# Attention probabilities transposed in 32x32 blocks by VectorE and moved between partition quadrants by DMA, with the contexts one slot later

## The chip, the core and the metric

The kernel runs on one core of a Trainium2 chip. Five engines work from queues of their own: TensorE (PE; its weight loads are shown as PEld), VectorE (DVE), ScalarE (ACT), GpSimd (POOL) and SyncE (SP), which issues the DMAs. They wait for each other through semaphores. The metric is the device time of one execution in microseconds; three runs of the kernel before gave 682.85, 683.15 and 683.16 us, median 683.15.

## The reference

Thirty-two graphs of 256 nodes with 384 features go through one masked self-attention of six heads of 64 columns, a residual and a layer norm:

```
q, k, v = heads(x @ Wq + bq), heads(x @ Wk + bk), heads(x @ Wv + bv)
scores  = q @ k.T / sqrt(64) + where(adj, 0, -9e15)
ctx     = softmax(scores) @ v            # per head, then heads side by side
y       = x + ctx @ Wf + bf
out     = (y - mean(y)) / sqrt(var(y) + 1e-5)
```

x is [32, 256, 384] in float32, adj is [32, 256, 256] and boolean.

## The kernel before, in words

One batch (graph) is the unit of work. `run` walks over slots s = 0 to 32; every engine has a function `slot` that holds its instructions of one slot, in the order written there, and no planner changes it. Slots 3 to 28 are a loop of two slots, the others are written out. T = 256 rows are J = 2 halves of 128 partitions; 384 columns are C = 3 thirds, and a third holds two heads. `par` is the parity of a batch, which picks one of two buffers.

Where full precision is wanted, a value is split into a rounded part (`_hi`, type float32r) and the rest (`_lo`), and a product is three matmuls: hi x hi, hi x lo, lo x hi (`product3`, L202).

In slot s, for batch s:
- PE (L334): `scores(s)` (L251, 36 matmuls) into six PSUM banks, `project_qk(s + 1)` and `project_v(s + 1)` (L208), `out_product(s - 1)` (L208), then for each head four 128x128 `transposes(s, h)` of the probabilities against an identity (L270), and `context(s)` (L286), which multiplies v by the transposed probabilities into `bank_c`.
- DVE (L522): `mask_scores` of each head (L460; mask, scale, and the row minimum of the negated scores), `invert` (1 / row sum, L467), `x_high(s + 2)` (rounding of the input, L448), `qk_low(s + 1)` (L478, L480), `make_mask` (L452), `ctx_low(s - 1)` (L472), and residual and layer norm of batch s - 1 (L489 to L503).
- ACT (L412): the exponentials with row sums (L369), q and k hi out of PSUM (L379, L380), v (L400), the copies of the transposed probabilities to SBUF (`copy_probsT`, L386), and the rounded contexts (`ctx_high`, L393).
- POOL (L600): the shift (bf and the bias of v through Wf) added to the residual (L585), `divide` of each head by its row sum (L591), `x_low(s + 2)` (L574), `inv_std` (L597).
- SP (L173): loads of xT and adj of batch s + 2 and of x of batch s, and the store of batch s - 2.

A queue is in order: an instruction that waits holds back all that stand behind it on its engine, DMA issues on SP included.

Of the kernel before, what the change touches and what calls it, by code (L numbers as in the profile page):

```python
# [13 lines left out]
P = 128  # L14
# [4 lines left out]
J = T // P  # L19
SCALE = 1.0 / float(np.sqrt(D))  # L20
# [5 lines left out]
LAST = B  # L26
# [5 lines left out]
def build(nc, xT, x, adj, wq, wk, wv, wf, bias_cols, bf, eye, out):  # L32
    with ExitStack() as ctx:  # L33
# [20 lines left out]
        ident = sb("ident", [P, P])  # L54
# [14 lines left out]
        q_hi, q_lo = sb("q_hi", [P, C, T], F32R), sb("q_lo", [P, C, T], F32R)  # L69
        k_hi, k_lo = sb("k_hi", [P, C, T], F32R), sb("k_lo", [P, C, T], F32R)  # L70
# [5 lines left out]
        probsT = sb("probsT", [P, HEADS, J, T])  # L76
# [10 lines left out]

# [5 lines left out]
        bcol_in, bf_in, ident_in = sem("bcol_in"), sem("bf_in"), sem("ident_in")  # L93
        xT_in, x_in, adj_arrived = sems("xT_in", 2), sems("x_in", 2), sems("adj_arrived", 2)
        stored = sems("stored", 2)
# [5 lines left out]
        s_mm, t_mm, c_mm = sems("s_mm", HEADS), sems("t_mm", HEADS), sems("c_mm", 2)  # L101
        v_mm, qk_mm, o_mm = sems("v_mm", J), sems("qk_mm", C), sems("o_mm", J)

        exp_done, probsT_done = sems("exp_done", HEADS), sems("probsT_done", HEADS)
        ctx_hi_done, v_done = sems("ctx_hi_done", 2), sems("v_done", J)
        qk_hi_done = sems("qk_hi_done", C)

        x_hi_done, mask_done = sem("x_hi_done"), sem("mask_done")
        masked, inv_done = sems("masked", HEADS), sems("inv_done", HEADS)
        ctx_lo_done = sems("ctx_lo_done", 2)  # L110
        qk_done = sems("qk_done", C)
# [4 lines left out]
        probs_done = sems("probs_done", HEADS)  # L116
# [9 lines left out]
        def dmas(n, par):  # L126

            return n * 8 + (16 - 8 * par)

# [16 lines left out]
        def _(sp):  # L146
# [43 lines left out]
            sp.dma_start(ident[:], eye).then_inc(ident_in, 16)  # L190
# [10 lines left out]
        def _(pe):  # L201
# [35 lines left out]
            def scores(s, c):  # L237

                wait(pe, qk_done[c], s + 1)
                if isinstance(s, int) and s == 0 and c == 0:  # L240
                    pe.wait_ge(qk_done[1], 1)
                    pe.wait_ge(qk_done[2], 1)
                if isinstance(s, int) and s == 0 and c == 1:
                    pe.wait_ge(v_done[0], 1)
                    pe.wait_ge(v_done[1], 1)
                for j in range(J):
                    cols = slice(j * P, (j + 1) * P)
                    for i, (a, b) in enumerate([(q_hi, k_hi), (q_lo, k_hi), (q_hi, k_lo)]):
                        for e in range(2):
                            rows = slice(e * D, (e + 1) * D)  # L250
                            last = pe.matmul(bank_s[2 * c + e][:, j * T:(j + 1) * T],  # L251
                                             a[rows, c, cols], b[rows, c, :], start=(i == 0), stop=(i == 2))
# [3 lines left out]
            def transposes(n, h):  # L256
                wait(pe, probs_done[h], n + 1)

                bank = bank_s[(h + 1) % HEADS]
                if h < 2:  # L260
                    if has(n + 1):
                        wait(pe, qk_done[h + 1], n + 2)
                elif h < 4:
                    if has(n + 1):
                        wait(pe, v_done[h - 2], n + 2)
                else:
                    wait(pe, y_done[h - 4], n)
                for kc in range(J):
                    for j in range(J):
                        last = pe.transpose(bank[:, kc * T + j * P:kc * T + (j + 1) * P],  # L270
                                            probs[:, h, j, kc * P:(kc + 1) * P], ident[:])
                last.then_inc(t_mm[h], 1)

            def context(n, c, par):
                if c == 0:
                    wait(pe, ctx_lo_done[0], n)
                    if isinstance(n, int) and n == 0:
                        pe.wait_ge(shift_done, 1)
                if c == 2:
                    wait(pe, ctx_lo_done[1], n)  # L280
                for h in (2 * c, 2 * c + 1):
                    wait(pe, probsT_done[h], n + 1)
                for kc in range(J):
                    for e in range(2):
                        h = 2 * c + e
                        last = pe.matmul(bank_c[e * D:(e + 1) * D, c * T:(c + 1) * T],  # L286
                                         v[par][:, kc, h * D:(h + 1) * D], probsT[:, h, kc, :],
# [4 lines left out]
            def out_product(n, j):  # L292
                rows = slice(j * P, (j + 1) * P)
                if j == 0:
                    wait(pe, ctx_lo_done[0], n + 1)
                    wait(pe, ctx_lo_done[1], n + 1)

                    if has(n + 1):
                        wait(pe, masked[5], n + 2)
                elif has(n + 2):  # L300

                    wait(pe, qk_done[0], n + 3)
                product3(bank_s[(5, 0)[j]][:, 0:H],
# [12 lines left out]
            def opening():  # L316
# [15 lines left out]
                pe.wait_ge(ident_in, 16)  # L332

            def slot(s, par, after):  # L334
# [3 lines left out]
                if has(s + 1):  # L338
                    for c in range(C):
                        project_qk(s + 1, c, 1 - par)  # L340
                    for j in range(J):
# [8 lines left out]
                if has(s):  # L350
                    for h in range(HEADS):
                        transposes(s, h)
                    for c in range(C):
                        context(s, c, par)
# [5 lines left out]
        def _(act):  # L360
# [12 lines left out]

            def qk_out(n, c):
                wait(act, qk_mm[c], n + 1)

                wait(act, s_mm[2 * c], n)
                wait(act, s_mm[2 * c + 1], n)
                act.activation(q_hi[:, c, :], bank_s[c][:, 0:T], ACT.Identity, bias=bcol[:, 0, c:c + 1])  # L379
                act.activation(k_hi[:, c, :], bank_s[c][:, T:2 * T], ACT.Identity, bias=bcol[:, 1, c:c + 1]  # L380
                               ).then_inc(qk_hi_done[c], 1)

            def copy_probsT(n, h):
                wait(act, t_mm[h], n + 1)
# [265 lines left out]
```

## Time and profile before

| | us |
|---|---|
| median of 3 runs | 683.15 (682.85 to 683.16) |
| the profiled execution's own time | 681.97 |
| its span | 680.2 |
| PE / PEld busy | 665.6 (98%) / 617.2 (91%) |
| DVE / ACT / POOL busy | 457.9 (67%) / 427.1 (63%) / 367.4 (54%) |
| DMA queue of SP | 19.5% of 16 engines |

The granted clock of PE was full nearly all the time (0.995 on average). A row of a group of instructions gives line, engine, operation, output <- inputs, shapes and count, then busy us and the mean ns of one. A row of the timeline gives the start, the busy time, and in brackets the idle time of the engine before it with what ended it. Matmul records overlap each other, so their durations do not add up; differences between starts do.

### The profile page before, as it was taken

The numbers are of one execution on the slowest core, as the hardware profiler recorded it, in microseconds if no ns is written. First come the engines' busy times: TensorE is split into PE (matmuls) and PEld (weight loads), VectorE is DVE, ScalarE is ACT, GpSimd is POOL, SyncE is SP. The second block draws the span as 40 slices with busy tenths as digits, with TensorE's granted clock in tenths as the row PEclk, the third lists the DMA queues.
The fourth block names the chain that finished last, engine by engine and source line by source line (L and its number), as shares of the span: only waits on it lengthen the run. The fifth ranks groups of instructions, "written<-read, shape, count | busy, mean of one in ns | idle before, by whom it ended". The sixth has DMA issues, their size and how long they took to land.

```text
span 680.2 us, 16286 instructions
## 1 busy us (share of the span) xinstructions
PE 665.6 (98%) x5586; PEld 617.2 (91%) x5586; DVE 457.9 (67%) x1607; ACT 427.1 (63%) x1287; POOL 367.4 (54%) x327
## 2 busy tenths in 40 slices
PE   7999999999999999999999999999999999999975
PEld 7999999999999999999999999999999999999964
DVE  4557666767667667667677667677667676667665
ACT  5767556667556676556576557676566675566652
POOL 3745446565456564456564466554465554565552
PEclk9999999999999999999999999999999999999989
DMA  7202220122220122211122211122211222200111
GB/s 252 82 5 74 71 74 28 52 71 73 69 73 27 50 73 71 72 56 44 50 73 69 73 49 50 51 73 69 73 35 47 68 73 69 73 28 25 47 47 47
DMA packets 29475, 42.73 MB, mean 63 GB/s; under 512 B 2320, under 2 KB 25360, under 8 KB 29456
## 3 DMA queue, kind: packets, MB, share of 16 engines
q1 hardware_dynamic: 29456, 42.48, 19.5%
q8 instruction: 11, 0.18, 0.1%
q14 instruction: 8, 0.07, 0.0%
HBM read 29.89 MB, written 12.58 MB: 62 GB/s over the span
## 4 chain that ended last, share of the span: by engine, by line
PE 96%; DVE 1%; DMA 1%; issue 0%; SPq 0%; ACT 0%; POOLq 0%; POOL 0%
PE bank_s L208 60%; PE bank_c L286 13%; PE bank_s L270 12%; PE bank_s L251 11%; DMA wq_raw<-wq_dram 1%; DVE probs L460 1%; DVE ctx_lo L472 0%; PE bank_c L312 0%; DVE wq_lo L441 0%; SPq L164 0%; ACT wq_hi L364 0%; POOLq L33 0%; ACT ctx_hi L393 0%; DVE stats L494 0%; DVE y L489 0%
## 5 line engine op out<-in xcount | busy, mean ns | idle before, releaser
L591 POOL TENSOR_TENSOR probs<-probs,inv 128x512 f32<-128x512 f32 x192 | 207.7, 1095 | 172.5 <-DVE inv L467 170.1
L369 ACT ACTIVATE probs<-probs,least 128x256 f32<-128x256 f32 x384 | 190.6, 500 | 45.1 <-DVE least L460 45.1
L460 DVE CUSTOM_DVE_ANT_0 probs<-bank_s,mask 128x256 f32<-128x256 f32 x384 | 140.9, 417 | 63.2 <-PE bank_s L251 63.2
L386 ACT COPY probsT<-bank_s 128x512 f32<-128x512 f32 x192 | 97.1, 612 | 98.1 <-PE bank_s L270 98.1
L597 POOL TENSOR_TENSOR rstd<-var_eps,minus_half 128x1 f32<-128x1 f32 x64 | 40.6, 635 | 122.8 <-DVE var_eps L498 122.8
L489 DVE TENSOR_TENSOR y<-bank_s,resid 128x384 f32<-128x384 f32 x64 | 35.5, 554 | 88.7 <-PE bank_s L208 88.7
L286 PE MATMUL bank_c<-probsT,v 128*64 128x256 f32 x768 | 89.9, 383 | 0.0
L270 PE MATMUL bank_s<-ident,probs 128*128 128x128 f32 x768 | 89.0, 272 | 0.0
L270 PEld LDWEIGHTS bank_s<-ident,probs 128*128 128x128 f32 x768 | 85.7, 141 | 1.4 <-issue 0.2
L503 DVE TENSOR_SCALAR y<-y,mean_var,rstd 128x384 f32<-128x384 f32 x64 | 76.6, 1198 | 14.3 <-POOL rstd L597 14.3
L208 PE MATMUL bank_s<-xT_hi,wq_hi 128*128 128x256 f32 x288 | 83.8, 292 | 2.4 <-DVE wq_lo L441 1.3
L208 PE MATMUL bank_s<-xT_hi,wk_hi 128*128 128x256 f32 x288 | 80.7, 280 | 0.0
L208 PE MATMUL bank_s<-xT_lo,wq_hi 128*128 128x256 f32 x288 | 80.1, 279 | 0.3 <-DVE xT_lo L510 0.3
L208 PE MATMUL bank_s<-xT_hi,wk_lo 128*128 128x256 f32 x288 | 80.4, 279 | 0.0
L208 PE MATMUL bank_s<-xT_lo,wk_hi 128*128 128x256 f32 x288 | 80.3, 279 | 0.0
L208 PE MATMUL bank_s<-xT_hi,wq_lo 128*128 128x256 f32 x288 | 80.1, 279 | 0.0
L286 PEld LDWEIGHTS bank_c<-probsT,v 128*64 128x64 f32 x768 | 52.3, 137 | 28.5 <-issue 5.4
L369 ACT ACTIVATION_READ_ACCUMULATOR probs<-probs,least 128x1 f32 x384 | 73.2, 191 | 0.0
L208 PE MATMUL bank_s<-wf_hi,ctx_hi 128*128 128x384 f32 x192 | 65.1, 339 | 5.0 <-DVE least L460 4.0
L478 DVE SCALAR_TENSOR_TENSOR q_lo<-bank_s,bcol,q_hi 128x256 fp32r<-128x256 f32 x96 | 46.2, 482 | 27.7 <-ACT k_hi L380 27.7
L208 PE MATMUL bank_s<-wf_lo,ctx_hi 128*128 128x384 f32 x192 | 64.8, 337 | 0.0
L208 PE MATMUL bank_s<-wf_hi,ctx_lo 128*128 128x384 f32 x192 | 64.8, 337 | 0.0
(58 smaller groups left out, 1534.5 us busy)
## 6 DMA issues: line engine op xcount, KB each, us to landing
xT_raw<-xT_dram SPq DMA_DIRECT2D x32, 384.0 KB, 3.2
resid<-x_dram SPq DMA_DIRECT2D x32, 384.0 KB, 3.0
out_dram<-y SPq DMA_DIRECT2D x32, 384.0 KB, 2.6
adj_in<-adj_dram SPq DMA_DIRECT2D x32, 64.0 KB, 1.7
wv_raw<-wv_dram SPq DMA_DIRECT2D x1, 576.0 KB, 6.3
wf_raw<-wf_dram SPq DMA_DIRECT2D x1, 576.0 KB, 8.3
wq_raw<-wq_dram SPq DMA_DIRECT2D x1, 384.0 KB, 4.8
wk_raw<-wk_dram SPq DMA_DIRECT2D x1, 384.0 KB, 5.3
```

Of the source, the lines that this page charges most:

```text
L208: last = pe.matmul(o, *three[i](c), start=(n == 0), stop=(n == len(ops) - 1))
L251: last = pe.matmul(bank_s[2 * c + e][:, j * T:(j + 1) * T], a[rows, c, cols], b[rows, c, :], start=(i == 0), stop=(i == 2))
L270: last = pe.transpose(bank[:, kc * T + j * P:kc * T + (j + 1) * P], probs[:, h, j, kc * P:(kc + 1) * P], ident[:])
L286: last = pe.matmul(bank_c[e * D:(e + 1) * D, c * T:(c + 1) * T], v[par][:, kc, h * D:(h + 1) * D], probsT[:, h, kc, :], start=(kc == 0), s ...
L369: e = act.activation(probs[:, h, j, :], probs[:, h, j, :], ACT.Exp, bias=least[:, h, j:j + 1], scale=-1.0, accum_out=total[:, h, j:j + 1])
L386: act.copy(probsT[:, h], bank_s[(h + 1) % HEADS][:].rearrange("p (k t) -> p k t", k=J)).then_inc(probsT_done[h], 1)
L460: m = dve.tensor_tensor_reduce(probs[:, h, j, :], bank_s[h][:, j * T:(j + 1) * T], mask[par][:, j, :], -SCALE, LEAST_START, ALU.add, ALU.m ...
L478: dve.scalar_tensor_tensor(q_lo[:, c, :], bank_s[c][:, 0:T], bcol[:, 0, c:c + 1], q_hi[:, c, :].bitcast(F32), ALU.add, ALU.subtract)
L489: dve.tensor_tensor(y[par][:, j, :], bank_s[(5, 0)[j]][:, 0:H], resid[par][:, j, :], ALU.add).then_inc(y_done[j], 1)
L503: dve.tensor_scalar(y[par][:, j, :], y[par][:, j, :], mean_var[:, j, 0:1], rstd[:, j:j + 1], ALU.subtract, ALU.mult).then_inc(normed[j], 1)
L591: pool.tensor_tensor(probs[:, h], probs[:, h], inv[:, h, :].unsqueeze(2).to_broadcast((P, J, T)), ALU.mult).then_inc(probs_done[h], 1)
L597: pool.tensor_tensor(rstd[:, j:j + 1], var_eps[:, j:j + 1], minus_half[:], ALU.pow).then_inc(rstd_done[j], 1)
```

## The change

The probabilities are no longer transposed by PE. DVE transposes each head's divided probabilities in blocks of 32x32 (`turn_blocks`): within a quadrant of 32 partitions. The result lies in `blocks` (two buffers), sorted by the quadrant r to which it belongs. SP then issues 16 DMAs of 96 KB a batch (`move_blocks`), from quadrant i of `blocks` to quadrant r of `probsT`, 32 partitions x 2 x 384 elements each. `context(s - 1)` stands in slot s, behind the q and k projections of batch s + 1. The copies of probsT on ACT are gone.

With it other work changes its place:
- q and k leave PSUM as float32 (`qk_out`), ACT rounds them in a copy of its own (`qk_high`), and POOL subtracts (`qk_low`), which DVE did before.
- `x_high(s + 2)` goes from DVE to ACT, where it is the first instruction of slot s.
- `out_product` writes to `bank_c`, and waits for both parts of `ctx_low`, which now stand between the block transposes 3, 4 and 5 on DVE.
- Residual and layer norm of a batch are spread over two slots, and there is one more slot (s = 33) at the end. The store is one slot later.

The core of the diff:

```diff
+            def move_blocks(n, par):
+
+                after = n + 1
+                wait(sp, blocks_done, after, apart=True)
+                wait(sp, c_mm[1], n)
+                for i in range(QUADS):
+                    for r in range(QUADS):
+                        sp.dma_start(probsT[r * BLOCK:(r + 1) * BLOCK, :, i].rearrange("p k h j b -> p k (h j b)"),
+                                     blocks[par][i * BLOCK:(i + 1) * BLOCK, :, r].rearrange("p k h j b -> p k (h j b)")
+                                     ).then_inc(moved[par], 16)
             def slot(s, par, after):
                 if has(s + 2):
                     load_xT(s + 2, par)
                     load_adj(s + 2, par)
                 if has(s):
                     load_x(s, par)
-                if has(s - 2):
-                    store(s - 2, par)
+                if has(s - 3):
+                    store(s - 3, 1 - par)
+                if has(s):
+                    move_blocks(s, par)
...
             def context(n, c, par):
                 if c == 0:
-                    wait(pe, ctx_lo_done[0], n)
+                    pe.wait_ge(moved[par], moves(n, par))
+                    wait(pe, v_done[0], n + 1)
+                    wait(pe, v_done[1], n + 1)
+                    wait(pe, y_done[0], n)
...
+            def x_high(n, par):
+
+                act.wait_ge(xT_in[par], dmas(n, par))
+                wait(act, v_mm[J - 1], n - 1)
+                act.copy(xT_hi[par][:], xT_raw[par][:]).then_inc(x_hi_done, 1)
+
+            def qk_high(n, c):
+
+                wait(act, qk_out_done[c], n + 1)
                 wait(act, s_mm[2 * c], n)
                 wait(act, s_mm[2 * c + 1], n)
+                act.copy(qk_hi[:, c], qk[:, c]).then_inc(qk_hi_done[c], 1)
...
             def slot(s, par, after):
+                if has(s + 2):
+                    x_high(s + 2, par)
                 if has(s):
                     for h in range(3):
                         exps(s, h)
                     if more:
                         qk_out(s + 1, 0)
+                        qk_high(s + 1, 0)
+                    for h in range(3, HEADS):
+                        exps(s, h)
+                if attend:
+                    ctx_high(s - 1, 0)
+                    ctx_high(s - 1, 1)
+                if more:
+                    for c in range(1, C):
+                        qk_out(s + 1, c)
+                        qk_high(s + 1, c)
+                    for j in range(J):
+                        copy_v(s + 1, j, 1 - par)
...
+            def turn_blocks(s, h, par):
+                wait(dve, probs_done[h], s + 1)
+                if h == 0 and (not isinstance(s, int) or s >= 2):
+                    dve.wait_ge(moved[par], moves(s - 2, par))
+                t = dve.transpose(blocks[par][:, :, :, h].rearrange("p k r j b -> p j (k r) b"),
+                                  probs[:, h].rearrange("p j (m a) -> p j m a", a=BLOCK))
+                if h == HEADS - 1:
+                    t.then_inc(blocks_done, 1)
```

On SP, in the loop, one slot of the kernel before (the rows in brackets name the semaphores that an instruction waits for):

```order
L149 ISA [waits x_lo_done,bf_in]
L149 DMA xT_raw<-xT_dram 128x768
L154 REGISTER_ALU [waits mask_done,bf_in]
L154 DMA adj_in<-adj_dram 128x512
L159 ISA [waits y_done1,bf_in]
L159 DMA resid<-x_dram 128x2x384
L170 ISA [waits normed1,bf_in]
L170 DMA out_dram<-y 128x2x384
```

The same slot of the changed kernel, with the first two rows of the slot behind it:

```order
L168 ISA [waits y_done1]
L168 DMA resid<-x_dram 128x2x384
L129 REGISTER_ALU [waits bf_in]
L179 ISA [waits normed1]
L179 DMA out_dram<-y 128x2x384
L189 DMA probsT<-blocks 32x2x384 [waits c_mm1,blocks_done,bf_in]
L189 DMA probsT<-blocks 32x2x384 x15
L158 ISA [waits x_lo_done,bf_in]
L158 DMA xT_raw<-xT_dram 128x768
```

The 16 moves of a batch, which wait for its last block transpose, stand between the store and the load of xT that opens the next slot.

On ACT, the beginning of a slot of the changed kernel (behind the copies of v of the slot before):

```order
L403 COPY v<-bank_s 128x384 [waits c_mm1,v_mm0]
L403 COPY v<-bank_s 128x384 [waits c_mm1,v_mm1]
L376 CAST xT_hi<-xT_raw 128x768 [waits v_mm1,xT_in0]
L367 ACTIVATE probs,total<-probs,least 128x256 [waits masked0]
L367 ACTIVATE probs,total<-probs,least 128x256
L367 ACTIVATE probs,total<-probs,least 128x256 [waits masked1]
```

In the kernel before, the cast of xT stood on DVE, behind the third inverse of the slot:

```order
L467 RECIPROCAL inv<-total 128x2 [waits exp_done2]
L445 ISA
L448 CAST xT_hi<-xT_raw 128x768 [waits v_mm1,xT_in1]
L478 SCALAR_TENSOR_TENSOR q_lo<-bank_s,bcol,q_hi 128x256 [waits qk_hi_done0]
L480 SCALAR_TENSOR_TENSOR k_lo<-bank_s,bcol,k_hi 128x256
```

It stands now ahead of all exponentials of a slot (L367 here, L369 before).

On DVE, the second half of a slot of the changed kernel:

```order
L478 STREAM_TRANSPOSE blocks<-probs 128x2x8x32 [waits moved1]
L465 RECIPROCAL inv<-total 128x2 [waits exp_done2]
L478 STREAM_TRANSPOSE blocks<-probs 128x2x8x32 [waits probs_done1]
L451 ISA
L452 TENSOR_SCALAR mask<-adj_in 128x512 [waits adj_arrived0]
L465 RECIPROCAL inv<-total 128x2 [waits exp_done3]
L478 STREAM_TRANSPOSE blocks<-probs 128x2x8x32 [waits probs_done2]
L465 RECIPROCAL inv<-total 128x2 [waits exp_done4]
L478 STREAM_TRANSPOSE blocks<-probs 128x2x8x32 [waits probs_done3]
L465 RECIPROCAL inv<-total 128x2 [waits exp_done5]
L129 REGISTER_ALU
L470 TENSOR_TENSOR ctx_lo<-bank_c,ctx_hi 128x512 [waits ctx_hi_done0]
```

The inverses of heads 2 to 5, for which POOL's divides wait, alternate with the block transposes, which wait for POOL's divides; `ctx_low` of the batch before comes after the last inverse.

## Rows read from the trace of the kernel before

**Rows 1.** The page: busy time of the engines, and the chain by engine.

```profile
PE 665.6 (98%) x5586; PEld 617.2 (91%) x5586; DVE 457.9 (67%) x1607; ACT 427.1 (63%) x1287; POOL 367.4 (54%) x327
...
PE 96%; DVE 1%; DMA 1%; issue 0%; SPq 0%; ACT 0%; POOLq 0%; POOL 0%
```

**Rows 2.** Timeline of PE: start us, busy us, engine, line, operation.

```profile
339.39 2.78 PE L270 MATMUL bank_s<-ident,probs 128*128 128x128 f32 x24
342.10 2.81 PE L286 MATMUL bank_c<-probsT,v 128*64 128x256 f32 x24
```

**Rows 3.** The chain in order of time: start us, us, what.

```profile
326.70 12.86 PE bank_s L208 x90
347.26 12.86 PE bank_s L208 x90
```

**Rows 4.** Timeline of one slot, 324 to 332 us, all engines.

```profile
324.28 0.38 PE L251 MATMUL bank_s<-k_hi,q_hi 64*128 64x256 f32 x2
...
325.39 0.42 DVE L460 CUSTOM_DVE_ANT_0 probs<-bank_s,mask 128x256 f32<-128x256 f32 x1 [1.85 <-PE bank_s L251]
...
326.09 0.42 DVE L460 CUSTOM_DVE_ANT_0 probs<-bank_s,mask 128x256 f32<-128x256 f32 x1
...
326.21 0.51 ACT L369 ACTIVATE probs<-probs,least 128x256 f32<-128x256 f32 x1 [1.43 <-DVE least L460]
...
326.77 0.69 DVE L472 TENSOR_TENSOR ctx_lo<-bank_c,ctx_hi 128x512 fp32r<-128x512 f32 x1
...
327.21 0.49 ACT L369 ACTIVATE probs<-probs,least 128x256 f32<-128x256 f32 x1
...
327.38 0.42 DVE L460 CUSTOM_DVE_ANT_0 probs<-bank_s,mask 128x256 f32<-128x256 f32 x1
...
330.82 4.46 POOL L591 TENSOR_TENSOR probs<-probs,inv 128x512 f32<-128x512 f32 x4 [0.40 <-DVE inv L467]
...
331.87 0.46 ACT L379 ACTIVATE q_hi<-bank_s,bcol 128x256 fp32r<-128x256 f32 x1
```

**Rows 5.** Groups by line and shape: busy us, mean ns | idle before.

```profile
L574 POOL TENSOR_TENSOR xT_lo<-xT_raw,xT_hi 128x768 fp32r<-128x768 f32 x31 | 57.2, 1845 | 0.8 <-DVE xT_hi L448 0.8
...
L364 ACT CAST wq_hi<-wq_raw 128x768 fp32r<-128x768 f32 x1 | 0.8, 832 | 2.0 <-DMA wq_raw<-wq_dram 2.0
```

**Rows 6.** Timeline, 321 to 324 us: normalise beside POOL, and the store.

```profile
321.51 1.82 POOL L585 TENSOR_TENSOR resid<-resid,shift 128x768 f32<-128x768 f32 x1
...
321.57 1.97 DVE L503 TENSOR_SCALAR y<-y,mean_var,rstd 128x384 f32<-128x384 f32 x1 [0.45 <-POOL rstd L597]
...
323.76 0.41 SPq L170 DMA_DIRECT2D out_dram<-y  x1
```

**Rows 7.** Issues of L154 (128 packets) and L159 (256): ns min/median/max.

```profile
L154 SPq DMA_DIRECT2D adj_in<-adj_dram x32: 327/345/1029, 4.3 to 599.7; - x32
...
L159 SPq DMA_DIRECT2D resid<-x_dram x32: 368/383/436, 14.8 to 648.6; - x32
```

**Rows 8.** DMA issues: count, KB each, median us to landing.

```profile
xT_raw<-xT_dram SPq DMA_DIRECT2D x32, 384.0 KB, 3.2
...
adj_in<-adj_dram SPq DMA_DIRECT2D x32, 64.0 KB, 1.7
```

**Rows 9.** The page's DMA queues: packets, MB, share of 16 engines.

```profile
q1 hardware_dynamic: 29456, 42.48, 19.5%
```

**Rows 10.** Timeline of PE at the last output product but one.

```profile
659.68 0.62 PE L208 MATMUL bank_s<-wf_hi,ctx_hi 128*128 128x384 f32 x1 [4.02 <-DVE least L460]
```

**Rows 11.** The same product in the chain in order of time.

```profile
659.68 4.93 PE bank_s L208 x18
```

**Rows 12.** That stretch: busy PE, PEld, DVE, ACT, POOL; granted clock; DMA.

```profile
660.00:665.00 5.00, 5.00 (x24) 4.96 (x24) 2.15 (x7) 1.09 (x6) 4.19 (x5) 0.69 0.01 3
```

**Rows 13.** The exponentials (L369): ns min/median/max, first and last start.

```profile
L369 ACT ACTIVATE probs<-probs,least x384: 491/499/513, 18.9 to 660.5; 128x256 f32<-128x256 f32 x192
```

**Rows 14.** Timeline, the last batch's first residual add.

```profile
672.83 0.56 DVE L489 TENSOR_TENSOR y<-bank_s,resid 128x384 f32<-128x384 f32 x1 [1.99 <-PE bank_s L208]
```

More of the change, by code:

```diff
@@ L19 @@
 J = T // P
+BLOCK = 32
+QUADS = P // BLOCK
 SCALE = 1.0 / float(np.sqrt(D))
@@ L251, in scores @@
                             last = pe.matmul(bank_s[2 * c + e][:, j * T:(j + 1) * T],
-                                             a[rows, c, cols], b[rows, c, :], start=(i == 0), stop=(i == 2))
+                                             a[rows, c, 0, cols], b[rows, c, 1, :], start=(i == 0), stop=(i == 2))
                             if j == J - 1 and i == 2:
                                 last.then_inc(s_mm[2 * c + e], 1)
[L256 to L272, printed above, removed]
             def context(n, c, par):
                 if c == 0:
-                    wait(pe, ctx_lo_done[0], n)
+                    pe.wait_ge(moved[par], moves(n, par))
+                    wait(pe, v_done[0], n + 1)
+                    wait(pe, v_done[1], n + 1)
+                    wait(pe, y_done[0], n)
                     if isinstance(n, int) and n == 0:
@@ L340, in slot @@
                         project_qk(s + 1, c, 1 - par)
+                if has(s - 1):
+                    for c in range(C):
+                        context(s - 1, c, 1 - par)
+                if has(s + 1):
                     for j in range(J):
@@ L524, in slot @@
                 if has(s):
+                    wait(dve, mask_done, after)
+                if has(s - 2):
+                    add_resid(s - 2, 1, par)
+                if has(s):
                     mask_scores(after, 0, par)
+                if has(s - 2):
+                    normalise(s - 2, 0, par)
+                    layer_norm(s - 2, 1, par)
+                if has(s):
                     mask_scores(after, 1, par)
-                if has(s - 1):
-                    ctx_low(s - 1, 0)
-                if has(s):
                     mask_scores(after, 2, par)
@@ L532, in slot @@
                     mask_scores(after, 3, par)
-                if has(s - 1):
-                    ctx_low(s - 1, 1)
+                if has(s - 2):
+                    normalise(s - 2, 1, par)
                 if has(s):
@@ L605, in slot @@
                 if has(s):
-                    for h in range(HEADS):
+                    for h in range(3):
                         divide(s, h)
+                if has(s + 1):
+                    qk_low(s + 1, 0)
+                if has(s):
+                    for h in range(3, HEADS):
+                        divide(s, h)
+                if has(s + 1):
+                    qk_low(s + 1, 1)
+                    qk_low(s + 1, 2)
                 if has(s + 2):
@@ L616, in _ @@
             pool.wait_ge(half_done, 1)
-            low(4)
+            for c in range(C):
+                if c == 2:
+                    low(4)
+                qk_low(0, c)
             x_low(1, 1)
```

155 lines of the change are left out of this document (59 added, 96 removed).

## The prediction

> **What bounds the kernel now.** I read the page's busy shares and its chain first. TensorE (PE) is busy for 98% of the span and the chain of work that ended last is 96% PE [rows 1]; VectorE (DVE), ScalarE (ACT) and GpSimd (POOL) stand at 67, 63 and 54%. Then I took one slot of the PE timeline: the 24 transposes run from 339.39, the 24 context matmuls from 342.10 [rows 2], so transposes cost 342.10 - 339.39 = 2.71 us a slot. The chain in order of time repeats every 347.26 - 326.70 = 20.56 us [rows 3]: that is the period of a slot, one batch, and PE fills it without a gap. 32 of them are 657.9 of the 680.2 us. So the kernel is bound by PE's own work, and by nothing else.
>
> **What the change takes from PE.** 2.71 us a slot; scores, projections, contexts and output product stay as they are. PE would need 20.56 - 2.71 = 17.85 us a slot. If that were the new period the time would fall by 32 x 2.71 = 87 us. The question is whether the work put in its place closes a slower loop.
>
> **What it adds, and where.** DVE: 6 block transposes; it loses 6 qk_low and one x_high. ACT: loses 6 copies of probsT, gains x_high and three copies qk_high. POOL: gains three qk_low. POOL becomes the fullest of the three, 367.4 / 32 = 11.5 us a slot and three qk_low of 1.23 (below), 15.2; DVE has 457.9 / 32 = 14.3 and gets 6 x 0.61, less what it loses. No sum is clearly over 17.85 us. The piece that matters is an order. SyncE (SP) now issues, at a slot's end, 16 moves that wait for the last block transpose of the batch; the load of xT for batch s + 2 is the next thing in its queue (slot s). And the ACT queue of that same slot s begins with x_high(s + 2), which waits for this very load, with all exponentials of batch s behind it. Before, the cast stood on DVE in mid-slot and the load had nothing long ahead of it. So there is a loop: blocks of batch s - 1 done, 16 moves issued, xT loaded, x_high, exponentials of batch s, divides, block transposes of batch s, moves, and so on. PE isn't in it. Its length is the period, if it is over 17.85 us.
>
> **Working it out,** from E = start of the first exponential of batch s.
> Durations: the exponentials of a head take 327.21 - 326.21 = 1.00 us, the two masks of a head 326.09 - 325.39 = 0.70, a 128x512 DVE operation takes its place for 327.38 - 326.77 = 0.61, and four divides took 4.46, so 1.1 each; a q_hi took 0.46, so with k_hi overlapping a little qk_out is about 0.7 [rows 4]. A POOL subtraction of 768 columns took 1845 ns, so 512 columns (qk_low) about 1.23; an ACT cast of 768 took 832 ns, so qk_high (512) about 0.6 [rows 5].
> - Divide 0 starts when head 0 is exponentiated and inverted: E + 1.3, ends 2.4.
> - DVE meanwhile does mask 3 and then normalise(s - 2, 1). In the trace such a normalise that met a POOL operation of 1.82 us took 1.97 and ended 0.21 us after it [rows 6]. Here it meets divide 0, ends at about 2.65, and inverse 1 comes at 2.8. Divide 1: 2.9 to 4.0.
> - DVE: masks 4 and 5 (1.4) to 4.2, block transpose 0 (0.61) to 4.8, inverse 2 at 5.0. Divide 2: 5.05 to 6.1. Then POOL has no more gaps: qk_low 1.23, three divides 3.3: 10.7.
> - ACT isn't late: heads 0 to 2 at 3.0, qk_out and qk_high 1.3, heads 3 to 5 at 7.4.
> - DVE at the end: block transpose 4 and the small ctx_low to 10.9, transpose 5 to 11.5. **Blocks done: E + 11.5.**
> - SP: 0.2 from the end of its releaser to an issue (323.54 to 323.76) [rows 6]. A DMA of 128 rows took 345 ns of SP, one of 256 rows 383 [rows 7]; with some 0.04 between neighbours I take 0.38 for a move (64 packets). 16 x 0.38 = **6.1 us**.
> - The xT load lands 3.2 us after its issue [rows 8]; x_high 0.83 and a start of 0.05.
> Sum: 11.5 + 0.2 + 6.1 + 3.2 + 0.9 = **21.9 us a slot**, over the 20.56 of before.
>
> **Unknown prices, from both sides.** An issue: 0.33 (shortest in rows 7) to 0.48 (the longest of 256 packets, 436 ns, and 0.04): 16 of them 5.3 to 7.7. I keep 0.38, as the medians lie there; the 1029 ns of the same rows is a single one. The block transpose: the trace has none; the nearest rows are 0.61 (128x512 in place) and, if it works at half that rate or is held off by POOL like the normalise, 1.2. I take 0.61 because that row has the same size and engine; 1.2 adds 2.3 us to the loop (the four on DVE's path between inverse 1 and the end). The data of the moves: queue q1's 29456 packets took 19.5% of 16 x 680.2 us [rows 9], 72 ns each; a batch's moves are 16 x 64 = 1024 packets, 64 an engine, 4.6 us, under the 6.1 of the issues. So the data hide behind the issues. The landing of xT: 3.2 is the median of 32 loads; a small load of 64 KB lands in 1.7 [rows 8], so 1.5 lower is the least, and a queue behind the moves (below) can add to it.
>
> **PE in the new period.** The output product of slot s waits for both ctx_low, which DVE's order puts behind inverse 5 and transpose 4: E + 10.9. It lasts 3.2 and opens the next slot at E + 14.2, 7.7 us ahead of the next E. There scores (326.70 - 324.28 = 2.4) and q and k projections (half the columns of a 12.86 piece, 6.4) come first, so the contexts stand at E + 23.0; their moves landed at E + 11.5 + 0.2 + 6.1 + 1.7 (the landing of a small load) [rows 8] = 19.5. PE idles about 4 us a slot, in one piece, ahead of the output product. At the end of the trace PE has just that: idle for 4.0 us up to 659.68, after which 18 matmuls of that product took 4.93 us and the granted clock of the stretch was 0.69 [rows 10 to 12], where 18 take 3.2 else (a quarter of the chain piece of rows 3, which holds 54 of 256 columns and 36 of 384). If this happens each slot it costs 1.7 us of PE, out of the 4, and the loop doesn't see it.
>
> **Sum.** The first exponential starts at 18.9 [rows 13]; the load of batch 2, for which it now waits, adds some 0.6: 19.5. The loop runs 29 times (batches 30 and 31 have no load ahead): 29 x 21.9 = 635.1. Then PE's order decides: E to E is 10.9 + 0.1 + 3.2 + 1.9 (score start to exponential, 326.21 - 324.28) = 16.1 for batch 30 and 17.9 for batch 31. After the last E comes a bare tail: blocks 10.3, moves 0.2 + 6.1, landing 2.2, contexts 2.7, their copies 1.0, product 3.2, and from its end to the span's end 6.1 (first add at 672.83, 1.6 for the second product's half before it, span 680.2) [rows 14]: 32. Together 19.5 + 635.1 + 34.0 + 32 = 720.6 against a span of 680.2. The profiled execution took 681.97, 1.8 over its span, and the median of the runs 683.15, 1.2 over that: **724 us**, 6% slower. The point of no change is a loop of (680.2 - 85.5) / 29 = 20.5 us.
>
> **Rivals.**
> - *Moves slower than their issues (0.20).* Each move reads 32 partitions and writes 32. If these share half of the paths that a load of 128 partitions uses, a packet takes twice 72 ns: 64 x 144 = 9.2 us a batch, 3.1 more than the issues, and xT queues behind them. Loop 25.0: 85.5 + 725 + 3 = 814 us. For it: all loads of the trace spread over 128 partitions, so 72 ns was never seen on 32. Against it: reads and writes may overlap, and 72 ns may hold waits on DRAM. The Trainium skill speaks for it: "SBUF — State Buffer", section "Door 1: The DMA port swizzle", says that 32 neighbouring partitions reach 8 of the 16 DMA ports, and no row here shows that.
> - *Slow block transposes (0.12).* 1.2 us each: loop 24.2, 790 us.
> - *Faster (0.20).* The mechanism is the price of the move on SP. If a move of 64 packets costs in proportion to packets (0.17 against 0.345 for 128), the issues take 2.8 and the data 4.6 decide: loop 20.4. If the way to blocks done is also short (POOL without a gap from E + 1.3: 6 divides, one qk_low, one transpose, 9.8), the loop is 18.7: 85.5 + 542 + 3 = 631 us. It decides as soon as blocks done plus moves fall from 17.6 to 16.2 us. At the end of this side (0.03 of the 0.20) xT isn't waited for at all and PE's 17.85 is the period: 85.5 + 518 + 3 = 606. Against it: rows 7 show 0.345 and 0.383 for 128 and 256 packets, so nearly all of an issue is fixed.
> - *No change within 0.2% (0.02)*, about what a measurement can tell: a loop within 0.05 us of 20.5.
>
> **Numbers.** The forecast, a loop of 20.7 to 22.9, has 0.46 (own range 689 to 753). Faster 0.20, same 0.02, slower 0.46 + 0.20 + 0.12 = 0.78. The range reaches down into the cheap moves to 672, leaving out about 0.10, and up to 800, leaving out the upper half of the slow moves, about 0.10.
>
> **What would show it.** PE's share falls to about 80%, with one wait a slot at the output product, released by ctx_low. ACT's longest wait is x_high for the DMA of xT, some 9 us a slot. SP's timeline shows 16 issues of 0.33 to 0.4 in a row with the xT load right behind; the blocks' last transpose 11.5 us after the first exponential; 0.6 us a transpose. Wrong it is if x_high doesn't wait, if issues are under 0.3 us, or if contexts wait for moves.

## The result, and the profile after

The changed kernel takes **857.38 us** (median of 4 runs, 855.81 to 859.11) against 683.0 us for the kernel before on the same chip (682.69 to 683.16): a ratio of 1.2554, 95% interval 1.2529 to 1.2579. The forecast was 724 us with a range of 672 to 800. So the sign came out as forecast, and the size is far outside the range. The profiled execution has a span of 853.3 us, where before had 680.2.

The page of the changed kernel, its busy shares and its chain by engine (the counterparts of [rows 1]), its DMA queue (of [rows 9]) and two groups:

```profile
PE 658.6 (77%) x4818; PEld 591.0 (69%) x4818; DVE 455.3 (53%) x1576; ACT 400.4 (47%) x1222; POOL 474.7 (56%) x423
...
q1 hardware_dynamic: 70272, 92.78, 41.3%
...
SPq 36%; DVE 17%; POOL 16%; DMA 12%; issue 11%; ACT 5%; PE 2%; POOLq 0%; DVEq 0%
...
L376 ACT CAST xT_hi<-xT_raw 128x768 fp32r<-128x768 f32 x31 | 25.7, 832 | 393.6 <-DMA xT_raw<-xT_dram 393.6
...
L478 DVE STREAM_TRANSPOSE blocks<-probs 128x512 f32<-128x512 f32 x192 | 132.6, 695 | 47.1 <-POOL probs L593 47.1
```

PE has gone from 98% busy to 77%, and from 96% of the chain to 2%. SP's queue, a mere issuer that no busy table lists, is now the largest part of the chain, 36%. ACT stands idle for 393.6 us ahead of x_high, released each time by the load of xT. The waits of the changed kernel (engine, line, releaser: us, times, longest) say the same of the others:

```profile
ACT xT_hi L376 <- DMA xT_raw<-xT_dram: 393.6, 29, 14.9
...
PE bank_c L229 <- DVE ctx_lo L470: 151.5, 31, 5.3
```

29 waits of 13.6 us on average (the forecast had some 9), one in each slot of the loop that the prediction described; PE's 31 waits at the output product are its consequence. One turn of the loop in the timeline of the changed kernel (start us, busy us, engine, line; rows put together from ACT, POOL, DVE and SP):

```profile
411.91 0.83 ACT L376 CAST xT_hi<-xT_raw 128x768 fp32r<-128x768 f32 x1 [13.80 <-DMA xT_raw<-xT_dram]
412.65 0.50 ACT L367 ACTIVATE probs<-probs,least 128x256 f32<-128x256 f32 x1
...
414.01 1.04 POOL L593 TENSOR_TENSOR probs<-probs,inv 128x512 f32<-128x512 f32 x1 [5.50 <-DVE inv L465]
...
414.58 0.69 DVE L503 TENSOR_SCALAR y<-y,mean_var,rstd 128x384 f32<-128x384 f32 x1
...
423.13 0.69 DVE L478 STREAM_TRANSPOSE blocks<-probs 128x512 f32<-128x512 f32 x1
...
423.88 10.23 SPq L189 DMA_DIRECT2D probsT<-blocks  x16
434.38 0.37 SPq L158 DMA_DIRECT2D xT_raw<-xT_dram  x1
...
437.37 0.83 ACT L376 CAST xT_hi<-xT_raw 128x768 fp32r<-128x768 f32 x1 [13.07 <-DMA xT_raw<-xT_dram]
438.11 0.51 ACT L367 ACTIVATE probs<-probs,least 128x256 f32<-128x256 f32 x1
```

The last block transpose ends at 423.13 + 0.69 = 423.82, 16 issues take SP 10.23 us, the load of xT goes out at 434.38 and lands 2.98 us later in the chain, the cast follows and then the next exponential: 438.11 - 412.65 = 25.46 us. Every other turn is some 0.5 us longer, where SP passes the end of its program's loop between the moves and the load. Over all 29 turns the mean is (775.38 - 22.18) / 29 = 25.97 us, from the first exponential of batch 0 to that of batch 29. The price of one issue is in the rows of the line that issues the moves (count: ns min/median/max, first and last start):

```profile
L189 SPq DMA_DIRECT2D probsT<-blocks x512: 585/597/2016, 34.3 to 835.2; - x171
...
DMA to landing us min/median/max: 2.1/2.1/3.7
```

597 ns each and 0.04 between neighbours. The shortest of 512 issues is 585 ns, so this is no average over good and bad ones.

### The profile page after: what moved, and what is told of

The parts are those of the page before. It is cut to its first block, busy times and chain, and to the rows that moved or that the text cites. A ratio compares the mean times of both kernels' runs of the same rounds, so it can differ in the third digit from the quotient of the medians.

```text
span 853.3 us, 15155 instructions
## 1 busy us (share of the span) xinstructions
PE 658.6 (77%) x4818; PEld 591.0 (69%) x4818; DVE 455.3 (53%) x1576; ACT 400.4 (47%) x1222; POOL 474.7 (56%) x423
## 3 DMA queue, kind: packets, MB, share of 16 engines
q1 hardware_dynamic: 70272, 92.78, 41.3%
## 4 chain that ended last, share of the span: by engine, by line
SPq 36%; DVE 17%; POOL 16%; DMA 12%; issue 11%; ACT 5%; PE 2%; POOLq 0%; DVEq 0%
SPq L189 35%; DMA xT_raw<-xT_dram 11%; POOL probs L593 9%; DVE blocks L478 7%; POOL qk_lo L605 5%; DVE probs L458 5%; ACT xT_hi L376 3%; DVE ctx_lo L470 3%; ACT probs L367 2%; DVE inv L465 1%; PE bank_c L291 1%; PE bank_c L229 1%; DMA wv_raw<-wv_dram 1%; DVE y L503 1%; DMA probsT<-blocks 1%
## 5 line engine op out<-in xcount | busy, mean ns | idle before, releaser
L229 PE MATMUL bank_c<-wf_hi,ctx_hi 128*128 128x384 f32 x192 | 94.2, 491 | 151.5 <-DVE ctx_lo L470 151.5
L376 ACT CAST xT_hi<-xT_raw 128x768 fp32r<-128x768 f32 x31 | 25.7, 832 | 393.6 <-DMA xT_raw<-xT_dram 393.6
L367 ACT ACTIVATE probs<-probs,least 128x256 f32<-128x256 f32 x384 | 189.8, 495 | 12.6 <-DVE least L458 12.6
L229 PEld LDWEIGHTS bank_c<-wf_hi,ctx_hi 128*128 128x128 f32 x192 | 56.1, 292 | 161.1 <-issue 161.1
L478 DVE STREAM_TRANSPOSE blocks<-probs 128x512 f32<-128x512 f32 x192 | 132.6, 695 | 47.1 <-POOL probs L593 47.1
L605 POOL TENSOR_TENSOR qk_lo<-qk,qk_hi 128x512 fp32r<-128x512 f32 x96 | 127.0, 1337 | 11.7 <-ACT qk_hi L390 11.6
L465 DVE RECIPROCAL inv<-total 128x2 f32<-128x2 f32 x192 | 26.5, 138 | 190.3 <-ACT probs L367 190.1
L489 DVE TENSOR_TENSOR y<-bank_c,resid 128x384 f32<-128x384 f32 x64 | 35.7, 557 | 106.7 <-PE bank_c L229 105.8
L229 PE MATMUL bank_c<-wf_lo,ctx_hi 128*128 128x384 f32 x192 | 89.1, 464 | 0.0
L229 PE MATMUL bank_c<-wf_hi,ctx_lo 128*128 128x384 f32 x192 | 87.7, 457 | 0.0
L229 PE MATMUL bank_s<-wv_hi,xT_hi 128*128 128x384 f32 x192 | 67.3, 352 | 10.8 <-DVE least L458 10.7
```

Of the source, the lines that this page charges most:

```text
L229: last = pe.matmul(o, *three[i](c), start=(n == 0), stop=(n == len(ops) - 1))
L367: e = act.activation(probs[:, h, j, :], probs[:, h, j, :], ACT.Exp, bias=least[:, h, j:j + 1], scale=-1.0, accum_out=total[:, h, j:j + 1])
L376: act.copy(xT_hi[par][:], xT_raw[par][:]).then_inc(x_hi_done, 1)
L465: dve.reciprocal(inv[:, h, :], total[:, h, :]).then_inc(inv_done[h], 1)
L478: t = dve.transpose(blocks[par][:, :, :, h].rearrange("p k r j b -> p j (k r) b"), probs[:, h].rearrange("p j (m a) -> p j m a", a=BLOCK))
L489: dve.tensor_tensor(y[par][:, j, :], bank_c[:, j * 512:j * 512 + H], resid[par][:, j, :], ALU.add).then_inc(y_done[j], 1)
```

## The experiments

Three theories stood at first. **A**: the loop through SP's queue sets the period. **B**: the moves' data or another queue set it, and x_high only waits along with them. **C**: with the loop open nothing but PE's own work is left, 17.85 us a slot. A question inside A was whether an issue costs by its bytes, by its rows, by the number of partitions, or by being an issue at all.

### Breaking the loop: e1_xt_early and e2_xhigh_late

`e1_xt_early` lets the load of xT go out one slot earlier, ahead of the moves that SP waits for:

```diff
             def slot(s, par, after):
+                if has(s + 3):
+                    load_xT(s + 3, 1 - par)
                 if has(s + 2):
-                    load_xT(s + 2, par)
                     load_adj(s + 2, par)
...
+            load_xT(2, 0)
             run(sp, slot)
```

> The load of xT for batch s + 3 is issued at the start of slot s, ahead of the 16 moves, where the changed kernel issues that of batch s + 2 behind the moves of the slot before. Nothing else moves. Theory A (the period is the loop moves issued, xT loaded, x_high, exponentials, block transposes): x_high no longer waits, ACT's 394 us of waiting go, and the period falls from 25.8 us to what comes next: the contexts then wait for the moves (blocks done about 15.5 us after a slot's scores start, plus 16 x 0.64 and 2.1 for the landing, against the contexts' place 8.8 us into the next slot), some 19 to 20 us a slot, 640 to 675 us. Theory B (the moves' data or another queue set the period, x_high only waits along with them): within 3% of 857 us. Theory C (nothing but PE is left): 17.85 us a slot, about 610 us.

`e2_xhigh_late` leaves SP as it is and takes the cast that waits from the head of ACT's slot to its end:

```diff
-                if has(s + 2):
-                    x_high(s + 2, par)
                 if has(s):
                     for h in range(3):
                         exps(s, h)
...
                         copy_v(s + 1, j, 1 - par)
+                if has(s + 2):
+                    x_high(s + 2, par)
```

> SP's queue stays as in the changed kernel; on ACT x_high(s + 2) stands at the end of slot s instead of its beginning, behind the exponentials and the copies of v. Theory A: the loop is opened at its other joint. The load lands about 11 us into the slot, before ACT comes to it, so the same 640 to 675 us as with the load issued early. Theory B: 857 us, and if it is only the late load (not the exponentials behind it) that hurts, x_low and the next projections wait now and it stays over 800 us.

Measured: e1 629.35 us (ratio to before 0.9223, 0.9207 to 0.9238) and e2 628.91 us (0.9211, 0.9194 to 0.9228). Either edit alone turns 25.5% slower into 8% faster. The loop is thereby shown by cutting it at two different links; nothing but the order of one load or one cast was changed, and in e1 no cast of xT waits for its load any more. B had both near 857. Of e1, the page and then the chain in order of time:

```profile
PE 592.7 (95%) x4818; PEld 535.5 (86%) x4818; DVE 447.3 (71%) x1576; ACT 410.8 (66%) x1222; POOL 479.5 (77%) x423
...
PE 79%; SPq 7%; POOL 5%; DVE 3%; DMA 2%; issue 2%; ACT 1%; POOLq 0%; ACTq 0%
```

```profile
312.23 2.35 PE bank_s L275 x36
...
330.32 2.35 PE bank_s L275 x36
```

PE is again what the chain is made of, and the period is 330.32 - 312.23 = 18.09 us. The moves cost SP as much as in the changed kernel (the timeline of SP in e1; the median of an issue is 597 ns again):

```profile
308.61 10.23 SPq L189 DMA_DIRECT2D probsT<-blocks  x16
```

So 10.23 us of issues stand in each slot of a kernel that is 8% faster than before, and cost nothing in the loop. At its ends they do: two bursts near the start and those of the last two batches are in the chain, which is SP's 7% there. I had expected of A that the moves' own chain would then bind at 19 to 20 us; it doesn't, and PE's own work does. On the period C's 17.85 was the nearer number; the time of 629 us lies between A's 640 to 675 and C's 610, outside of both.

### What an issue costs: e4_64_parts, e8_128_parts, e3_rows_3k, e5_from_dram

All four keep the loop and change the moves alone. In e4, e5 and e8 probsT does not receive the transposed probabilities in their places (e5 fills it with x), so these three compute something else and only time the moves. e4 and e8 move the same bytes with fewer and larger DMAs. In e4:

```diff
-                for i in range(QUADS):
-                    for r in range(QUADS):
-                        sp.dma_start(probsT[r * BLOCK:(r + 1) * BLOCK, :, i].rearrange("p k h j b -> p k (h j b)"),
-                                     blocks[par][i * BLOCK:(i + 1) * BLOCK, :, r].rearrange("p k h j b -> p k (h j b)")
+                W = 2 * BLOCK
+                for q in range(QUADS):
+                    for r in range(2):
+                        sp.dma_start(probsT[r * W:(r + 1) * W, :, q].rearrange("p k h j b -> p k (h j b)"),
+                                     blocks[par][(1 - r) * W:(2 - r) * W, :, q].rearrange("p k h j b -> p k (h j b)")
```

> 8 moves of 64 partitions a batch instead of 16 of 32, the same bytes and rows; the blocks then don't land where they belong. If a move costs SP a fixed 0.60 us an issue, SP's burst falls from 10.2 to 5.2 us, the loop by 5.1, and the time by 29 x 5.1 to about 710 us. If the issue is held back by the data or costs by rows, each issue takes 1.2 us and the time stays at 857.

In e8 the same four lines give way to:

```diff
+                for q in range(QUADS):
+                    sp.dma_start(probsT[:, :, q].rearrange("p k h j b -> p k (h j b)"),
+                                 blocks[par][:, :, q].rearrange("p k h j b -> p k (h j b)")
```

> 4 moves of 128 partitions a batch in the place of the 16, the same bytes; each partition's blocks stay in their partition, so nothing is exchanged between quadrants. SP's burst is 4 x 0.64 = 2.6 us, so the data come last here. If a DMA between quadrants or halves moves at half rate because it reaches half of the paths, these four land in about the time of a load of 1.5 MB over 128 partitions at some 290 GB/s, 5.4 us, xT behind them: the loop is 11.2 + 0.3 + 5.4 + 3.1 + 0.9 = 21 at most and about 20 if the load's own latency overlaps, 700 us or less, and the share of the DMA engines beside it near 1. If SBUF to SBUF moves at the 203 GB/s of the run with 64 partitions whatever the partitions, the data take 7.7 us, and the time is that run's 729 or more.

`e3_rows_3k` lays blocks and probsT out with the quadrant ahead of the key half (and the columns of k and of the adjacency in that order), so that a move is 32 rows of 3072 B and no longer 64 of 1536 B:

```diff
-        blocks = pair("blocks", [P, J, QUADS, HEADS, J, BLOCK])
-        probsT = sb("probsT", [P, J, QUADS, HEADS, J, BLOCK])
+        blocks = pair("blocks", [P, QUADS, J, HEADS, J, BLOCK])
+        probsT = sb("probsT", [P, QUADS, J, HEADS, J, BLOCK])
```

> The changed kernel with blocks and probsT laid out so that a move is 32 rows of 3072 bytes instead of 64 of 1536 (the keys of the scores are in another order, and the mask with them); 16 moves in the same place. If an issue from SBUF to SBUF costs by rows or by the second dimension of its pattern, it falls well under 0.60 us (half the rows: about 0.45), the loop by 2.4 and the time to about 785 us. If the 0.60 is fixed per issue, the time stays within 1% of 857 us.

`e5_from_dram` keeps number, shape and target of the moves and changes where they read:

```diff
-                                     blocks[par][i * BLOCK:(i + 1) * BLOCK, :, r].rearrange("p k h j b -> p k (h j b)")
+                                     x[2 * i:2 * i + 1].rearrange("b (j p) d -> p (b j) d", p=P)[r * BLOCK:(r + 1) * BLOCK]
```

> The 16 moves keep their shape, 32 x 2 x 384 into probsT, but read x in DRAM instead of blocks in SBUF. If an issue is dear because both ends lie in SBUF, it falls from 0.60 to 0.35 to 0.40 us, the loop by 16 x 0.22 = 3.5, the time to about 755 us. If it is dear because of its shape (32 partitions), it stays 0.60 and 857 us.

Measured, one run each, with before between 681.4 and 684.0 us on the same chips: e3 849.0, e5 773.46, e4 729.15, e8 668.34 us. The differences are far larger than the spread of any kernel here (0.5%), but for the 1% between e3 and the changed kernel, on which nothing is built. Their issue rows, in the order e3, e5, e4, e8:

```profile
L189 SPq DMA_DIRECT2D probsT<-blocks x512: 512/592/1659, 35.4 to 829.8; - x171
```

```profile
L189 SPq DMA_DIRECT2D probsT<-x_dram x512: 328/427/1714, 36.0 to 754.5; - x171
...
315.71 7.39 SPq L189 DMA_DIRECT2D probsT<-x_dram  x16
```

```profile
L190 SPq DMA_DIRECT2D probsT<-blocks x256: 590/610/1517, 35.4 to 707.8; - x128
...
319.69 5.32 SPq L190 DMA_DIRECT2D probsT<-blocks  x8
...
307.69 0.83 ACT L377 CAST xT_hi<-xT_raw 128x768 fp32r<-128x768 f32 x1 [9.44 <-DMA xT_raw<-xT_dram]
...
329.35 0.83 ACT L377 CAST xT_hi<-xT_raw 128x768 fp32r<-128x768 f32 x1 [9.26 <-DMA xT_raw<-xT_dram]
```

```profile
L188 SPq DMA_DIRECT2D probsT<-blocks x128: 606/624/1320, 36.3 to 646.3; - x128
...
332.18 2.95 SPq L188 DMA_DIRECT2D probsT<-blocks  x4
...
320.17 0.83 ACT L375 CAST xT_hi<-xT_raw 128x768 fp32r<-128x768 f32 x1 [7.29 <-DMA xT_raw<-xT_dram]
...
339.86 0.84 ACT L375 CAST xT_hi<-xT_raw 128x768 fp32r<-128x768 f32 x1 [7.28 <-DMA xT_raw<-xT_dram]
```

Put side by side, from SBUF to SBUF. The loop is the mean of the 29 turns, from the first exponential of batch 0 to that of batch 29; single turns of e4 and e8 are 329.35 - 307.69 = 21.66 and 339.86 - 320.17 = 19.69.

| move | median ns | issues a batch | loop us |
|---|---|---|---|
| 64 rows on 32 partitions, 96 KB (the change) | 597 | 16 | (775.38 - 22.18) / 29 = 25.97 |
| 32 rows of twice the length, 96 KB (e3) | 592 | 16 | (770.50 - 23.90) / 29 = 25.74 |
| 64 partitions, 192 KB (e4) | 610 | 8 | (656.91 - 23.93) / 29 = 21.83 |
| 128 partitions, 384 KB (e8) | 624 | 4 | (597.72 - 24.17) / 29 = 19.78 |

Four times the bytes cost an issue 27 ns more in the median; half the rows save 5. So the price is per issue, up to e8: there the four together take 2.95 us and not 4 x 0.66 = 2.65, because the last one (at 334.18) took 0.95 while the DMA engines were full. What moves the price is the two ends. The same shape read from DRAM has a median of 427 ns (e5), and 16 of them take 7.39 us in place of 10.23. SBUF as the source is not dear by itself either: the store of y, from SBUF to DRAM with 256 packets, has a median of 406 ns in the kernel before:

```profile
L170 SPq DMA_DIRECT2D out_dram<-y x32: 372/406/421, 56.1 to 677.3; - x32
```

Of the pairs of ends seen here only SBUF to SBUF costs 0.6 us. Why isn't settled, and a move of 32 partitions with DRAM as its target was not tried. The loop follows the number of issues, though not in full: going from 16 moves to 8 takes away 10.2 - 5.3 = 4.9 us of issues and the loop loses 4.1; from 8 to 4, 2.4 and 2.0. What is given back stands, in the main, in the landings. The DMA groups of e4, then of e8 (count, KB each, median us to landing):

```profile
probsT<-blocks SPq DMA_DIRECT2D x256, 192.0 KB, 3.5
...
xT_raw<-xT_dram SPq DMA_DIRECT2D x32, 384.0 KB, 4.1
```

```profile
probsT<-blocks SPq DMA_DIRECT2D x128, 384.0 KB, 3.7
...
xT_raw<-xT_dram SPq DMA_DIRECT2D x32, 384.0 KB, 4.3
```

With 16 moves these are 2.1 and 3.1. Once the same data go out in fewer issues the load of xT lands 1.0 to 1.2 us later, behind the moves' data. That is the rival "moves slower than their issues", and it shows only in kernels with another way of issuing, here and in e7. Stretches of the changed kernel, of e4 and of e8 in which moves flow (window, its us, busy PE, PEld, DVE, ACT, POOL; granted clock; DMA share, GB/s):

```profile
424.50:434.00 9.50, 9.50 (x83) 9.12 (x82) 5.42 (x21) 0.00 (x0) 5.60 (x5) 0.91 0.60 145
```

```profile
321.00:325.00 4.00, 4.00 (x27) 3.75 (x28) 2.01 (x5) 0.00 (x0) 2.51 (x3) 0.69 0.96 251
```

```profile
314.00:316.00 2.00, 2.00 (x20) 1.75 (x20) 1.43 (x5) 0.00 (x0) 2.00 (x2) 1.00 1.02 366
```

145 GB/s at a share of 0.60 with 16 moves: the queue has room. With 64-partition moves the engines are full at 251 GB/s, with 128-partition moves at 366; both stretches lie ahead of the load of xT. The Trainium skill ("SBUF — State Buffer", section "Door 1: The DMA port swizzle") has 32 neighbouring partitions, or the 64 of one half, reach 8 of 16 ports, and all 128 reach 16. The direction of 251 against 366 agrees; the ratio here is 1.5 and not 2. In the changed kernel, with a landing whose median is its minimum, the issues came last and this decided nothing.

e3 came out as the price per issue had it, within 1% of 857. My misses here: e5 came out 18 us over what an issue of 0.35 to 0.40 gives (it was 0.43), and e4 19 us over its number, because of the landings just shown. e8 came out at the low end, with a loop of 19.8 where I had 20 to 21.

### Both at once, and a shorter end: e6_early_3k, e7_short_tail

`e6_early_3k` is e1 and e3 together.

> The same layout together with the load of xT ahead of the moves. With the loop open PE sets 18.1 us a slot in either layout, so only the tail can gain from cheaper moves: 629 us if the issue stays at 0.60, about 624 if it falls to 0.45 (two bursts in the tail stand bare).

629.32 us (0.9206, 0.9188 to 0.9225), the same as e1: rows of twice the length give nothing once the loop is cut.

`e7_short_tail` is e1 with two probsT buffers, the moves of the last two batches issued half by SP and half by ACT, and in the last slot block transposes 4 and 5 ahead of ctx_low:

```diff
+                if isinstance(s, int) and B - 2 <= s < B:
+                    act.wait_ge(blocks_done, s + 1)
+                    act.wait_ge(c_mm[1], s - 1)
+                    issue_moves(act, par, (2, 3))
...
+                if tail:
+                    turn_blocks(s, 4, par)
+                    turn_blocks(s, 5, par)
                 if has(s - 1):
                     ctx_low(s - 1, 0)
```

> The load of xT ahead of the moves, two buffers for probsT, the 16 moves of the last two batches shared between the queues of SP and ACT, and in the last full slot the block transposes 4 and 5 ahead of ctx_low, which waits there for the moves of the batch before. If the price is an issue's time in one queue, each of the two bare bursts of 10.2 us halves and the second no longer stands behind the first: 10 to 18 us less than 629, so 611 to 619 us. If the two queues share what makes an issue dear, the bursts stay and only the reordering helps: 619 to 629.

625.47 us (0.9152, 0.9126 to 0.9177), against 629.32 for e6 on the same chip: 3.9 us, where the price in one queue would have given 10 or more; it lies in the range of the other theory, that the two queues share what makes an issue dear. It is the fastest kernel of this study. Its issues by engine, those of the last batch, and its end in the chain in order of time:

```profile
L156 SPq DMA_DIRECT2D probsT<-blocks x496: 585/597/1728, 35.7 to 603.7; - x166
L156 ACTq DMA_DIRECT2D probsT<-blocks x16: 602/823/1132, 581.9 to 604.1; - x16
...
598.48 5.99 SPq L156 DMA_DIRECT2D probsT<-blocks  x8
...
598.48 6.71 ACTq L156 DMA_DIRECT2D probsT<-blocks  x8
...
604.06 4.22 DMA probsT<-blocks
608.32 4.52 PE bank_c L297 x24
```

Two issuers don't halve the time: of the last batch SP's eight issues take 5.99 us and ACT's 6.71, where eight of SP alone take 5.1, and the last move lands 604.06 + 4.22 - 598.48 = 9.8 us after the first issue. In the changed kernel this is 11.8 (835.22 + 2.21 - 825.62, rows further down), so 2.0 us are saved. An issue of ACT takes 823 ns in the median, but its first of that batch took 0.60 us, as SP's do, and of SP's eight the first four took 0.60 to 0.61 and the last four 0.67 to 0.94. By then the DMA engines are full, as the window shows (columns as for the windows above):

```profile
601.00:605.00 4.00, 4.00 (x14) 4.00 (x13) 1.45 (x4) 0.00 (x0) 0.55 (x1) 0.50 0.97 223
```

A share of 0.97 at 223 GB/s, against 0.60 at 145 with SP alone: two queues bring the moves of 32 partitions to the limit of their data, and what is left to gain on the issues is small. That the full engines also make the issues longer fits the times, but no run separates it from the two queues as such.

## Why the prediction missed

Its steps for the loop, with what the trace of the changed kernel shows:

| step | predicted us | measured us |
|---|---|---|
| exponential to blocks done | 11.5 | 423.82 - 412.65 = 11.2 |
| to the first issue | 0.2 | 0.06 |
| **16 issues** | **6.1** | **10.2** |
| last issue to the issue of xT | left out | 0.27, and 0.79 every other turn |
| landing of xT | 3.2 | 3.0 to 3.1 |
| x_high and start | 0.9 | 0.74 |
| loop | 21.9 | 25.97 |

- **What bounds the kernel: right.** The loop from blocks to moves, xT, x_high and exponentials, without PE in it, is what the trace shows and what e1 and e2 prove.
- **The price of an issue: the step that failed.** I took 0.38 us from [rows 7] with 0.33 and 0.48 as its bounds. It is 0.60 and 0.04, with no issue under 0.585. [Rows 7] are reads from DRAM all of them; a move has both ends in SBUF, and no row of before had that. e5 splits the error: the source is worth 10.23 - 7.39 = 2.8 us a batch, and the other 7.39 - 6.1 = 1.3 are there with the same shape read from DRAM, too (0.427 in the median, and a gap, where I took 0.38 with the gap). I took the spread of these rows as the uncertainty of an operation that was not among them. (10.23 - 6.1) x 29 = 120 us of the 133 by which the span missed; the small terms of the table nearly cancel.
- **Block transposes, POOL, DVE's order: right**, 0.62 us apart (695 ns each), so the rival of 1.2 us falls. The normalise beside divide 0 was held back as forecast: it took 0.69 us, where it takes 0.48 with no operation of POOL beside it, and ended at 415.27, 0.22 us after the divide (414.01 + 1.04) and 2.62 us after the exponential, where I had 2.65. The whole way was 0.3 us shorter than forecast; divide 2, for one, started at 4.8 and not at 5.05.
- **The data hide behind the issues: right in outcome, and by luck.** The moves land in 2.1 us in the median and at the least, so "moves slower than their issues" did not happen; that 857 lies above even its 814 is due to the issues and to the ends. But the data take more than my 4.6 us a batch. Queue q1 was busy for 41.3% of 853.3 = 352 us of each engine, against 19.5% of 680.2 = 133 before; if all of the difference is the moves', they take (352 - 133) / 32 = 6.9 us a batch, an estimate. That is over the 6.1 that I gave the issues: at my price of an issue the data would have come last. The same sum for e8, whose moves span 128 partitions, gives (0.415 x 666.3 - 133) / 32 = 4.5:

```profile
q1 hardware_dynamic: 64128, 92.75, 41.5%
```

  So the rival's premise held in part: by this estimate moves of 32 partitions take 1.5 times as long for their data, and not twice, and the dearer issues hid it. The full engines of e7's last burst show the same limit.
- **The rival "faster"** needed issues that cost by packets. e3 with half the packets in a move, and e4 and e8 with more of them, show the opposite.
- **PE in the new period: right in kind.** I forecast an idle piece of 4 us ahead of the output product, a lowered clock and 4.9 us for 18 matmuls, unseen by the loop. PE's row and the window behind it, and the product in the chain where it is on the path, near the end:

```profile
423.35 0.66 PE L229 MATMUL bank_c<-wf_hi,ctx_hi 128*128 128x384 f32 x1 [5.24 <-DVE ctx_lo L470]
...
423.40:427.00 3.60, 3.60 (x13) 3.60 (x14) 0.81 (x2) 0.90 (x3) 3.60 (x3) 0.61 0.34 82
...
786.09 5.82 PE bank_c L229 x18
```

  5.24 us idle, then a granted clock of 0.61, a mean between the levels of 1.2 and 2.4 GHz; 18 matmuls took 5.82 us, where e1, without the idle piece, has 3.12. It lengthens no turn of the loop: contexts and scores have room after it.
- **Outside the loop: 14.6 us too little,** 85.5 against 853.3 - 29 x 25.97 = 100.2. The first exponential starts at 22.2 and not 19.5: its cause is no DMA but POOL, which I had left out of the opening. With qk_low now on it, wv_low starts at 15.27 (11.44 before), the copies of v on ACT wait for the product of wv_low, and the cast of xT and the exponentials stand behind them. Further, batch 30 takes 793.66 - 775.38 = 18.3 and not 16.1, batch 31 811.51 - 793.66 = 17.9 as forecast, and the end 41.8 and not 32. The chain of the changed kernel at its end:

```profile
817.21 2.15 DMA probsT<-blocks
819.40 3.31 PE bank_c L291 x16
...
824.97 0.62 DVE blocks L478
825.62 0.60 SPq L189
...
835.22 2.21 DMA probsT<-blocks
837.47 5.37 PE bank_c L291 x24
```

  My end began 10.3 us after the exponential and ran on bare. But the transposes 4 and 5 of the last batch stand behind ctx_low of batch 30 on DVE, which waits for its contexts, and those for moves that land at 819.4: blocks are done at 825.6, 14.1 us after the exponential at 811.51. (One of batch 30's 16 issues alone, at 807.46, took 2.02 us, 1.4 more than the rest.) I had followed that wait for PE and not for DVE. With 3.8 for this, 4.1 for the issues and 2.7 for contexts that took 5.37 us after a long pause in place of 2.7, the end is 10 us longer.

The chance of 0.78 for slower was sound. The range was not: it held every case in which an issue costs what [rows 7] show, and nothing beyond. With 0.64 us in the sum the forecast would have been 21.9 + 16 x 0.26 = 26.1 us a turn and, with the bare burst of the end, 724 + 30 x 4.2 = 850 us, 0.9% under what was measured. The rest is the other 10.5 us at the start and the end, less 4 for a loop of 25.97 and not 26.1.

## What to carry to other kernels

Where a change puts many small DMAs on one queue, price the issues first (here 0.64 us each between two SBUF tiles, for 96 and for 192 KB), and then read what stands behind them in the queue: a load that the next stage needs must be issued ahead of any instruction that waits for this stage. With ten microseconds of issues a slot this kernel is 25% slower in one order and 8% faster in another. When the trace has no row of the new kind (here SBUF to SBUF), the spread of its nearest relatives is no bound, so keep the end open or weigh how the sum moves if it is twice as much.

## What the runs showed of the hardware

- A DMA issue on SP's queue from SBUF to SBUF took 592 to 624 ns in the median for 96 to 384 KB and for 32 to 128 partitions; from DRAM, in the shape of the change, 427 ns; a store from SBUF to DRAM of 384 KB, 406 ns.
- With SP and ACT issuing at once, an issue of ACT took 823 ns in the median, and SP's own rose from 0.60 to as much as 0.94 us.
- Sixteen moves of 32 partitions drew 145 GB/s at a DMA share of 0.60 from one queue, bound by their issues, and 223 GB/s at 0.97 from two; 64-partition moves filled the DMA engines at 251 GB/s, 128-partition ones at 366.
- A transpose in 32x32 blocks of 128x512 f32 on DVE took 695 ns, and they follow each other at 0.62 us, like an ordinary operation of that size in [rows 4].
